# Mixing of Fourier modes: GpSimd makes the weights' high parts, ScalarE three of four negations, VectorE one

## The diff under test

`NEG` is the number of the four negated blocks that VectorE makes; it goes from 3 to 1, and ScalarE makes the others. The scaled high parts of the weights (`prepare`) move from ScalarE to GpSimd, which makes them with a product by the broadcast scale, one for each round, in a loop ahead of its stores of the last stage.

```diff
-        NEG = 3
+        NEG = 1
         XV = KQ + NEG
...
             for i in range(4):
                 pool.wait_ge(s_st[i], 16 * (NSTEP // 4))
+
+            pool.wait_ge(s_wm, 6)
+            pool.wait_ge(s_bn1, NSTEP * Q // 2)
+            for m in range(G * NK):
+                wait(pool, s_mx, m - 3)
+                pool.tensor_tensor(w16[:, m % NK, 0, :, :, :].rearrange("p y r o -> p (y r o)"),
+                                   wturned[:, m * KYC:(m + 1) * KYC, :, :].rearrange("p y r o -> p (y r o)"),
+                                   wscale[:, 0:1].broadcast_to([P, KYC * 2 * C]), ALU.mult).then_inc(s_wh, 1)
...
-            def prepare(g, k):
-                m = NK * g + k
-                wait(act, s_mx, m - 3)
-                src = wturned[:, bass.ds(g * MODES + k * KYC, KYC), :, :].rearrange("p y r o -> p (y r o)")
-                act.activation(w16[:, k, 0, :, :, :].rearrange("p y r o -> p (y r o)"), src, ACT.Copy,
-                               scale=wscale[:, 0:1]).then_inc(s_wh, 1)
...
                         negate(*near(g, k, 1))
-                    if exists(m + 2, G * NK):
-                        prepare(*near(g, k, 2))
...
-            prepare(0, 0)
-            prepare(0, 1)
```

## The computation

```python
x = x + depthwise_conv_9x9(group_norm(x), edge padding)          # 32 groups: each channel by itself
x = x + irfft2(pad(einsum('bixy,ioxy->boxy', rfft2(group_norm(x))[:, :, :32, :32], w_re + 1j * w_im)))
```

## Where the time went without the edit

| | before |
|---|---|
| median of 3 runs | 693.98 us (693.4 to 695.22) |
| profiled execution | 691.72 us |
| its span | 690.0 us |
| VectorE busy in 455 to 470 us | 14.31 of 15 us |
| TensorE busy there | 13.75 of 15 us |
| ScalarE busy there | 12.92 of 15 us |
| GpSimd busy there | 0.00 of 15 us |

### Its profile

The page is one execution under the profiler, slowest core; times in us unless marked ns, Lnnn a source line. Parts: engine busy times, 40 slices in busy tenths (PEclk is TensorE's granted clock), DMA queues, the critical chain, the costliest instruction groups (busy, mean ns, idle before and its releaser), DMA issues.

```text
span 690.0 us, 17837 instructions
## 1 busy us (share of the span) xinstructions
PE 595.9 (86%) x5819; PEld 448.7 (65%) x5819; DVE 503.1 (73%) x1278; ACT 446.3 (65%) x968; POOL 211.3 (31%) x149
## 2 busy tenths in 40 slices
PE   5999999999999999999999954989989777777730
PEld 3678787778777877878787734888865433333310
DVE  5597887889788878978897569999937555555530
ACT  3877787678767777777787635888777444444420
POOL 0101442334143414332443260000017554545440
PEclk9999999999999999999999995899999999999985
DMA  9367667766776777667763310000019999999999
GB/s 250 109 193 210 198 194 207 218 185 199 212 208 177 200 213 201 192 197 214 199 190 124 123 51 2 4 2 0 1 10 192 198 197 197 197 197 198 197 197 165
DMA packets 177200, 110.74 MB, mean 160 GB/s; under 512 B 4745, under 2 KB 176905, under 8 KB 177161
## 3 DMA queue, kind: packets, MB, share of 16 engines
q1 hardware_dynamic: 143369, 76.70, 39.0%
q0 software_dynamic: 33792, 33.56, 30.7%
HBM read 43.13 MB, written 67.11 MB: 160 GB/s over the span
## 4 chain that ended last, share of the span: by engine, by line
PE 56%; DMA 20%; DVE 9%; issue 6%; ACT 4%; POOL 1%; DVEq 1%; POOLq 0%; SPq 0%; ACTq 0%
DMA out_dram<-wall 19%; PE banks L484 18%; PE banks L493 16%; PE banks L515 9%; PE banks L522 4%; PE banks L451 4%; DVE arena L953 2%; DVE arena L955 2%; ACT arena L641 2%; DVE arena L960 2%; POOL out_dram L410 1%; PE banks L458 1%; DVE arena L941 1%; DVE wall L1005 1%; PE banks L436 1%
## 5 line engine op out<-in xcount | busy, mean ns | idle before, releaser
L656 ACT ACTIVATE arena<-banks,bias_x,norm 128x128 f32<-128x128 f32 x512 | 193.4, 463 | 77.1 <-PE banks L484 75.9
L484 PEld LDWEIGHTS banks<-arena 128*128 128x128 f32 x1024 | 125.0, 191 | 38.3 <-issue 37.3
L484 PE MATMUL banks<-arena 128*128 128x128 f32 x1024 | 140.7, 280 | 0.8 <-ACT arena L641 0.8
L410 POOL DMA_DIRECT2D out_dram<-wall x64 | 82.3, 1286 | 177.2 <-DVE wall L1005 167.9
L493 PE MATMUL banks<-arena 128*128 128x128 f32 x1024 | 135.5, 275 | 0.9 <-ACT arena L656 0.8
L902 DVE TENSOR_TENSOR arena<-arena,banks 128x512 f32<-128x512 f32 x128 | 87.0, 680 | 54.6 <-PE banks L493 53.6
L493 PEld LDWEIGHTS banks<-arena 128*128 128x128 f32 x1024 | 124.6, 192 | 2.0 <-issue 1.0
L609 PE MATMUL banks<-wall,t 128*128 128x512 f16 x384 | 93.8, 380 | 36.5 <-DVE wall L999 36.5
L907 DVE BATCH_NORM_STATS2 stats<-arena 128x6 f32<-128x256 f32 x256 | 98.0, 425 | 4.4
L836 DVE BATCH_NORM_STATS2 stats<-arena 128x6 f32<-128x256 f32 x256 | 93.8, 417 | 0.8 <-DMA arena<-in_x_dram 0.8
L774 ACT ACTIVATE wall<-banks,wout 128x512 f32<-128x512 f32 x64 | 44.0, 688 | 75.7 <-DMA out_dram<-wall 74.0
(11 more groups left out here) (92 smaller groups left out, 710.3 us busy)
## 6 DMA issues: line engine op xcount, KB each, us to landing
arena<-in_x_dram SPq DMA_DIRECT2D x64, 512.0 KB, 5.3
out_dram<-arena SPq DMA_DIRECT2D x128, 256.0 KB, 3.5
out_dram<-wall POOLq DMA_DIRECT2D x64, 512.0 KB, 19.7
arena<-in_w_real_dram SPq DMA_DIRECT2D x32, 128.0 KB
arena<-in_w_imag_dram SPq DMA_DIRECT2D x32, 128.0 KB
tb<-in_tables_band_dram SPq DMA_DIRECT2D x1, 711.0 KB, 4.6
t<-in_tables_dram SPq DMA_DIRECT2D x1, 256.0 KB, 6.1
t<-in_tables_dram SPq DMA_DIRECT2D x1, 176.0 KB, 2.5
```

Of the source, the lines that this page charges most:

```text
L410: pool.dma_start(out_oct(t), ob[:, k, :, :, :].rearrange("p c e w -> p c (e w)"), accum_op=ALU.add).then_inc(s_os[k], 16)
L484: mm = pe.matmul(ps_1[j % 2][:, q * P:(q + 1) * P], xs[:, e, c, :], tband[:, 0, c, :], start=True, stop=True)
L656: ac = act.activation(v[:, j % 2, q, :], ps_1[j % 2][:, q * P:(q + 1) * P], ACT.Identity, bias=bias_x[:, e, c:c + 1], scale=norm[:, e, 1, ...
```

## Timing with the edit

Run time went up by 2.2%.

| | before | after |
|---|---|---|
| median | 694.5 us (693.4 to 695.22) | 709.67 us (708.38 to 710.25) |
| ratio to before, 95% interval | | 1.0217 [1.02, 1.0233] |
| span of the profiled execution | 690.0 us | 707.3 us |
| the mixing: VectorE's first weight low part to ScalarE's first instruction of the last stage | 415.47 to 509.52: 94.05 us | 419.25 to 526.35: 107.10 us |

The kernel is 2.2% slower; the medians are 15.2 us apart. The two profiled executions are 17.3 us apart by their spans, as the one of the kernel before was quicker than its median. Of these 17.3 us, 13.05 us lie in the mixing.

What follows compares the result with a forecast made beforehand. VectorE was taken to bound the mixing: 2.25 us of its own work plus a 0.7 us hold by GpSimd's product make 2.95 us a round, so 31 x 0.28 = 9 us more, 703 us, range 685 to 713.

Steps and rivals of the forecast that it cites:

- its likeliest case: Mixing: GpSimd's product covers VectorE's PSUM subtraction and holds the rest up; 2.95 us a round, 9 us more, 703 us.
- VectorE sets the pace of the mixing at 2.67 us a round: Mixing, 32 rounds: VectorE runs 2.67 us a round with hardly a gap; TensorE waits 0.26 us for its fill.
- A hold of 0.7 us a round: Mixing: GpSimd's 1.04 us product covers the 0.35 us subtraction from PSUM and holds VectorE's other work up for 0.7 us.
- VectorE's need of 2.25 us without two negations: Mixing: VectorE loses two negations of 0.21 us a round and would need about 2.25 us.
- ScalarE's sum staying about the same: Mixing: ScalarE gives up one weight product (two took 1.33 us) and gets two negations (0.71 us), sum about unchanged.
- The way to the other side: Mixing: GpSimd and VectorE do not hold each other up; round falls to TensorE's 2.41 us, saving 8 us; faster 0.30.

## Afterwards

### Why the prediction held, and which of its steps were off

The main cause of the 15 us is that VectorE stands still for most of the time in which GpSimd makes its product: 0.73 us in a round of 3.13 us. With the product cut to 2 of its 512 columns from the fifth round on, and all else as changed, the kernel took 691.79 us instead of 709.67; with the product made twice in those rounds it took 727.8 us; with the product on GpSimd and no negation moved it took 717.51 us. The prediction had VectorE held up as its likeliest case, 703 us in a range of 685 to 713.

- VectorE sets the pace of the mixing at 2.67 us a round, so what holds it counts in full: this held. With VectorE still without a gap, rounds went to 3.13 us, and the mixing took 13 of the 17 us that the profiled span gained.
- A hold of 0.7 us a round: the size was right and the reason was not. The forecast let the product run for 0.35 us beside the subtraction from PSUM, which it would not disturb. The product in fact starts when a round's matmuls end, in the middle of the copies, and hardly ever meets the subtraction. The copy in progress is finished and the next one waits: 3.13 us less the 2.40 us that VectorE needs undisturbed is a hold of 0.73 us out of a product of 1.09 us. That the two sizes agree is luck.
- VectorE's need of 2.25 us without two negations: mis-sized. It is 2.40 us: the changed kernel's last two rounds, where GpSimd is done, took that long, and so did rounds with the product cut to two columns. The forecast took the negations' whole 0.42 us off, but three copies back to back took 0.92 us, over 0.3 us each, where a copy followed by a negation lets that one start after 0.2 us. That makes up to 31 x 0.15 = 5 us. The mixing as a whole, in which the first round and the last two had no product beside them, took 13 us more where the forecast had 9, so 4 of the 7 us by which the forecast was low lie there.
- The start: left out. GpSimd makes its first four products ahead of the mixing, while VectorE converts the last image's modes; that conversion grew from 4.55 to 6.77 us, 2.2 us more on the path. With these two the forecast would have been 703 + 4 + 2 = 709 us.
- ScalarE's sum staying about the same: off. The forecast set two negations at 0.71 us, as they stood at the start of the mixing, against one weight product. In the steady rounds three negations take 1.29 us, and ScalarE needs 2.62 us a round; before, it waited for 0.33 us in a round of 2.67 us and so needed 2.34 us.
- The way to the other side, 686 us at TensorE's own 2.41 us a round: only part of it exists with this division of work. With GpSimd's length taken out, rounds took 2.40 us, VectorE's own need, up to about the 15th, until ScalarE had fallen so far behind that it held them at its 2.62 us. The mixing took 4.3 us less than before, the start took some 2 us of that back, and the kernel took 691.79 us, 0.3% less than the kernel before beside it (693.45 us). The change had little to win.

The Trainium skill's page "SBUF — State Buffer", section "Who interferes with whom", says that GpSimd and VectorE exclude each other for a whole instruction when VectorE copies or scales in its two-port modes, and that a VectorE instruction with two inputs in SBUF contends with a GpSimd instruction that reads SBUF. The traces agree: a copy of 0.28 us took 1.01 us, a negation of 0.21 us took 1.05 us, and the low part of 0.75 us took 1.41 us beside a second product.

A row can mislead here. The waits of the changed kernel named ScalarE's negations as what ended most of TensorE's idle time (5.4 us against 2.6 us for the copies). In a steady round the negations ended just 0.1 us after the copies, and with only GpSimd's length taken out, that wait was gone from the rows while ScalarE made the same negations. Where an engine waited for two others, the row named the last event and not the cause; what showed the cause was the instruction on the busy engine that had grown.

### What to carry to other kernels

An idle GpSimd isn't free help for a busy VectorE: a product of 1.09 us on it cost VectorE 0.73 us a round here, more than the 0.27 us that the two negations gave back. Before moving work, add up all engines that would then be near the limit: with ScalarE at 2.62 us against a pace of 2.67 us, even a product of two columns gained only 4.3 of 94 us in the mixing. If GpSimd must work, look at when its waits let it start, and which VectorE instructions stand there; no run here moved the product to another place.

### What the runs showed of the hardware

A small VectorE instruction waited like a large one: an addition of one element a partition took 0.87 us instead of 0.15 us beside GpSimd's products, 0.7 us more, as a copy of 512 elements a partition did (1.01 us instead of 0.28). An addition with one input in PSUM did not wait: it took 0.68 us beside GpSimd's work in the first stage of the kernel before, its usual time. GpSimd itself lost little in the steady rounds (1.09 us against 1.04 us for the nearest product of before), but 0.3 us a product where it ran back to back beside VectorE's conversion (1.35 us each).

TensorE's granted clock was low where TensorE waited more: from 450 to 470 us it was 1.00 before (busy for 18.22 us), 0.52 in the changed kernel (16.57 us) and 1.00 again with the product cut to two columns (18.87 us). At 0.52, close to the lower of its two levels of 1.2 and 2.4 GHz, a round's 48 matmuls took 1.46 us instead of 1.36 us, and VectorE, busy for 19.18 of the 20 us, still set the pace.
